# The last two cells of four heads worked in halves of 256 queries, in an attention kernel on eight cores

### Which function is being tuned?

```python
q, k, v = _heads(q, H), _heads(k, H), _heads(x, H)
scores = jnp.einsum('bhtd,bhsd->bhts', q, k) * scale
scores = jnp.where(causal, scores, NEG_INF)
attn = jax.nn.softmax(scores, axis=-1)
y = jnp.einsum('bhts,bhsd->bhtd', attn, v)
e = v[:, :, 1:, :] - y[:, :, :-1, :]
w = jnp.tril(jnp.einsum('bhtd,bhsd->bhts', qa, ka))
y2 = jnp.einsum('bhts,bhsd->bhtd', w, e)
y2 = jnp.concatenate([jnp.zeros_like(y2[:, :, :1, :]), y2], axis=2)
return merge(y) @ W_proj + merge(y2) @ W_proj
```

### Which lines change?

The last two cells are each cut into two cells of 256 queries, so there are 18. A block of a cut cell holds all four heads in one group of scores and one exponential of 128x1024, where a whole cell has two groups of two heads. The units of a cut cell are grouped within its half. The row of maxima of a half is brought by eight transfers instead of four. The work from the last whole cell up to the last cell but one is dealt evenly over the units that are left, not cell by cell. Three blocks, now of the first half of the last cell, are still kept back. The products, the sums and the copies read the new indices; the accumulator is copied out once for both halves of a cell.

```diff
-    cells = [(c, n) for c in range(CPB) for n in range(NQ)]
+    whole = [(c, n, 0, TPC) for c in range(CPB) for n in range(NQ)]
+    SPLIT = [cell[:2] for cell in whole[-2:]]
+    HALF = TPC // 2
+    cells = whole[:-2] + [(*cell, i, i + HALF) for cell in SPLIT for i in (0, HALF)]
     NG = len(cells)
-    blocks = [(g, j) for g, (c, _) in enumerate(cells) for j in range(TPC * (c + 1))]
+    blocks = [(g, j) for g, (c, _, _, end) in enumerate(cells) for j in range(TPC * c + end)]
     first_block = [blocks.index((g, 0)) for g in range(NG)] + [len(blocks)]
     COLS = QH * TPC
     ROWS_STORED = 16 * HALVES * SHARE
+    def rows_stored(g):
+        return ROWS_STORED * (PAIR if is_split(g) else 1)
     NEGATE = 3
-    def cut(c, j):
-        return max(0, P * (j - TPC * c))
+    def queries(g, j):
+        c, _, start, end = cells[g]
+        return P * max(start, j - TPC * c), P * end
+    def count(g, j):
+        t0, t1 = queries(g, j)
+        return t1 - t0
+    def is_diagonal(g, j):
+        return j >= TPC * cells[g][0] + cells[g][2]
+    def is_split(g):
+        return cells[g][:2] in SPLIT
+    first_part = [0]
+    for g, _ in blocks:
+        first_part.append(first_part[-1] + (1 if is_split(g) else SHARE))
+    block_of_part = [b for b in range(len(blocks)) for _ in range(first_part[b + 1] - first_part[b])]
     def units(g):
-        c, _ = cells[g]
+        c, _, start, end = cells[g]
         def diagonal(i, h):
+            if is_split(g):
+                if i == 0:
+                    return []
...
             return [(i, h, c, 0)] + ([(0, h, c, P * (i + 1))] if i == 2 else [])
         found = []
-        for i in range(TPC):
+        for i in range(start, end):
             for pair in range(PAIR):
                 heads = range(SHARE * pair, SHARE * (pair + 1))
                 found += [[(i, h, seg, 0)] for seg in range(c) for h in heads]
                 found += [diagonal(i, h) for h in heads if diagonal(i, h)]
-        assert sum(len(unit) for unit in found) == TPC * QH * (c + 1)
+        assert sum(len(unit) for unit in found) == (end - start) * QH * (c + 1)
         return [("unit", g, unit) for unit in found]
...
-    def work(c, j):
-        return CH - cut(c, j) + (MASK_COLUMNS if j >= TPC * c else 0)
+    def work(g, j):
+        return count(g, j) + (MASK_COLUMNS if is_diagonal(g, j) else 0)
     def order():
         ready = [min(turn_of[g] + 1 + AFTER_TURN, len(peaks)) for g in range(NG)] + [len(peaks)]
         goal = list(ready)
         for g in range(1, NG - 1):
-            c, n = cells[g]
+            c, n = cells[g][:2]
             goal[g] += int(LEAD * n / NQ * (ready[g + 1] - ready[g])) if c + 1 < CPB else 0
+        paced = NG - 2 * len(SPLIT) - 1
+        spans = [sum(work(g, j) for j in range(first_block[g + 1] - first_block[g])) for g in range(paced, NG - 1)]
+        room = len(peaks) - ready[paced]
+        for x in range(1, len(spans)):
+            goal[paced + x] = max(ready[paced + x], ready[paced] + room * sum(spans[:x]) // sum(spans))
         plan, w = [], 0
         for b, (g, j) in enumerate(blocks):
-            columns = [work(cells[g][0], i) for i in range(TPC * (cells[g][0] + 1))]
-            whole = sum(columns[:len(columns) - EARLY]) if g == NG - 2 else sum(columns)
+            columns = [work(g, i) for i in range(first_block[g + 1] - first_block[g])]
+            total = sum(columns[:len(columns) - EARLY]) if g == NG - 2 else sum(columns)
             before = max(ready[g] - w, 0)
-            upto = goal[g] + -(-(goal[g + 1] - goal[g]) * min(sum(columns[:j + 1]), whole) // whole)
+            upto = goal[g] + -(-(goal[g + 1] - goal[g]) * min(sum(columns[:j + 1]), total) // total)
             upto = max(upto, w)
             plan.append((b, range(w, upto), before))
             w = upto
     for b, todo, before in order():
         g, j = blocks[b]
         steps += [("peak", w, 0) for w in todo[:before]]
-        for x in range(3):
-            if x < 2:
-                steps.append(("scores", b, x))
-            elif b:
-                steps.append(("product", b - 1, 0))
-            share = (len(todo) - before + 2 - x) // (3 - x)
+        places = [("scores", b, half) for half in range(first_part[b + 1] - first_part[b])]
+        places += [("product", b - 1, 0)] if b else []
+        for x, place in enumerate(places):
+            steps.append(place)
+            share = -(-(len(todo) - before) // (len(places) - x))
             steps += [("peak", w, 0) for w in todo[before:before + share]]
             before += share
         tile = j - FIRST_EARLY
...
+        def scores_of(tile, g, h, first_column, columns):
+            at = first_column + (CH // 2 * (h // SHARE) if is_split(g) else 0)
+            return tile[:, h % SHARE, at:at + columns]
+        def sums_index(g):
+            return whole.index((*cells[g][:2], 0, TPC))
...
                 def rows(g):
-                    c, n = cells[g]
+                    c, n, start, end = cells[g]
                     sp.wait_ge(peak_read, START + turn_of[g] + 1)
                     for e in range(SHARE):
                         for i in range(HALVES):
                             row, head = HROWS * e + SH + i, PAIR * n
-                            sp.dma_start(qst[c % BUFS][row:row + 1, head:head + PAIR, :
-                                                       ].rearrange("o a (i t) -> o (a i) t", t=P),
-                                         mrow[g % 2][COLS // SHARE * e:COLS // SHARE * (e + 1), i, :]
-                                         ).then_inc(m_loaded[g], 16)
-                for g, (c, n) in enumerate(cells):
+                            if not is_split(g):
+                                sp.dma_start(qst[c % BUFS][row:row + 1, head:head + PAIR, :
+                                                           ].rearrange("o a (i t) -> o (a i) t", t=P),
+                                             mrow[g % 2][COLS // SHARE * e:COLS // SHARE * (e + 1), i, :]
+                                             ).then_inc(m_loaded[g], 16)
+                                continue
+                            for a in range(PAIR):
+                                at = TPC * (PAIR * e + a) + start
+                                sp.dma_start(qst[c % BUFS][row:row + 1, head + a, P * start:P * end
+                                                           ].rearrange("o (i t) -> o i t", t=P),
+                                             mrow[g % 2][at:at + end - start, i, :]).then_inc(m_loaded[g], 16)
+                for g, (c, n, _, _) in enumerate(cells):
...
                 def scores(b, half):
                     g, j = blocks[b]
-                    c, n = cells[g]
-                    t0 = cut(c, j)
-                    wd = CH - t0
-                    diag = j >= TPC * c
+                    c, n = cells[g][:2]
+                    t0, t1 = queries(g, j)
+                    wd, s = t1 - t0, first_part[b] + half
+                    diag = is_diagonal(g, j)
                     if j == 0 and half == 0:
-                        pe.wait_ge(m_loaded[g], ROWS_STORED)
-                    pe.wait_ge(exp_done, START + 2 * b + half - 1)
-                    for e in range(2):
-                        h = 2 * half + e
+                        pe.wait_ge(m_loaded[g], rows_stored(g))
+                    pe.wait_ge(exp_done, START + s - 1)
+                    some = range(QH) if is_split(g) else range(SHARE * half, SHARE * (half + 1))
+                    for h in some:
                         keys = kst[j // TPC][rows_of(h), column(n, h), P * (j % TPC):P * (j % TPC + 1)]
-                        last = nc.tensor.matmul(score[half][:, e, 0:wd], keys,
-                                                qst[c % BUFS][rows_of(h), column(n, h), t0:CH],
+                        last = nc.tensor.matmul(scores_of(score[s % 2], g, h, 0, wd), keys,
+                                                qst[c % BUFS][rows_of(h), column(n, h), t0:t1],
                                                 start=True, stop=not diag)
-                    if diag:
-                        for part in range(2):
-                            for e in range(2):
-                                rows, queries = rows_of(e), slice(HROWS * part, HROWS * (part + 1))
-                                last = nc.tensor.matmul(score[half][:, e, queries], first.pick[part][rows, :],
-                                                        first.mask_kq[rows, :], start=False, stop=(part == 1))
+                        if diag and h % SHARE:
+                            for part in range(2):
+                                for e in (h - 1, h):
+                                    rows = rows_of(e)
+                                    last = nc.tensor.matmul(scores_of(score[s % 2], g, e, HROWS * part, HROWS),
+                                                            first.pick[part][rows, :], first.mask_kq[rows, :],
```

(58 more changed lines are left out.)

### What did one profiled run look like?

The page is one execution under the profiler, slowest core; times in us unless marked ns, Lnnn a source line. Parts: engine busy times, 40 slices in busy tenths (PEclk is TensorE's granted clock), DMA queues, the critical chain, the costliest instruction groups (busy, mean ns, idle before and its releaser), DMA issues. The chain is left out here.

```text
span 560.7 us, 10996 instructions; the slowest of 8 cores (554.8 to 560.7 us)
## 1 busy us (share of the span) xinstructions
PE 493.4 (88%) x4108; PEld 196.5 (35%) x4108; DVE 447.5 (80%) x1178; ACT 326.0 (58%) x412; POOL 51.1 (9%) x106
## 2 busy tenths in 40 slices
PE   0969997887899999999999999999999997877997
PEld 0545765132323223222222231322322222423885
DVE  2478273986989999999999999999999992532774
ACT  1065533464456776577766667777777887664000
POOL 1721000200010100030000000000000000211222
PEclk9989999577879999999999999999999999989999
DMA  7327941053002400000704000000000003312001
GB/s 196 103 76 214 197 142 34 16 83 61 31 20 54 82 20 21 1 19 2 114 2 151 2 0 2 2 1 2 2 0 2 1 1 95 117 36 77 12 20 48
DMA packets 29158, 28.88 MB, mean 52 GB/s; under 512 B 3505, under 2 KB 28338, under 8 KB 29106
## 3 DMA queue, kind: packets, MB, share of 16 engines
q1 hardware_dynamic: 26626, 24.26, 17.9%
q10 hardware_dynamic: 1840, 1.84, 1.1%
q0 software_dynamic: 640, 2.10, 1.0%
HBM read 16.52 MB, written 11.54 MB: 50 GB/s over the span
## 5 line engine op out<-in xcount | busy, mean ns | idle before, releaser
L1317 ACT ACTIVATE prob<-score 128x1024 f32<-128x1024 f32 (+3 forms) x320 | 271.3, 895 | 125.6 <-PE score L1188 68.4
L1342 DVE TENSOR_REDUCE pmax<-slot 128x1 f32<-128x512 f32 x384 | 239.3, 682 | 7.3 <-PE slot L1153 7.1
L1153 PE MATMUL slot<-kst,qst 64*128 64x512 f16 (+3 forms) x640 | 187.8, 365 | 25.7 <-DVE pmax L1337 7.8
L1181 PE MATMUL score<-qst,kst 64*128 64x512 f16 (+3 forms) x640 | 151.8, 356 | 2.5 <-ACT prob L1317 2.1
L1204 PE MATMUL acc<-prob,val 128*17 128x512 f32 (+3 forms) x1280 | 152.7, 549 | 0.2 <-ACT yraw L1298 0.2
L1153 PEld LDWEIGHTS slot<-kst,qst 64*128 64x128 f16 x640 | 50.0, 95 | 207.4 <-DVE pmax L1342 126.7
L1337 DVE CUSTOM_DVE_ANT_0 sums<-slot,mask_qk 128x256 bf16<-128x256 f32 (+3 forms) x256 | 111.0, 485 | 5.0 <-PE slot L1153 2.5
L1181 PEld LDWEIGHTS score<-qst,kst 64*128 64x128 f16 x640 | 38.1, 95 | 22.9 <-ACT prob L1317 11.3
L1188 PE MATMUL score<-mask_kq,pick 64*128 64x64 f16 x512 | 44.4, 195 | 0.0
L1188 PEld LDWEIGHTS score<-mask_kq,pick 64*128 64x128 f16 x512 | 34.9, 99 | 11.4 <-issue 1.8
L1204 PEld LDWEIGHTS acc<-prob,val 128*17 128x17 f32 x1280 | 21.6, 96 | 36.3 <-issue 31.7
(11 more groups left out here) (153 smaller groups left out, 362.8 us busy)
## 6 DMA issues: line engine op xcount, KB each, us to landing
kst<-k_scratch SPq DMA_DIRECT2D x24, 128.0 KB, 4.3
qst<-q_scratch SPq DMA_DIRECT2D x24, 128.0 KB, 6.5
x_all<-x_in SPq DMA_DIRECT2D x4, 512.0 KB, 9.8
xn_scratch<-xn SPq DMA_DIRECT2D x4, 512.0 KB, 5.5
q_scratch<-part SPq DMA_DIRECT2D x8, 256.0 KB, 3.5
k_scratch<-part SPq DMA_DIRECT2D x8, 256.0 KB, 3.2
y_scratch<-yt POOLq DMA_DIRECT2D x8, 256.0 KB, 2.3
earlier_yraw<-y_scratch SPq DMA_DIRECT2D x4, 512.0 KB, 4.5
```

Source lines behind the costliest of these rows:

```text
L1153: last = nc.tensor.matmul(slot[w % SLOTS][:, at:at + wd], qst[c % BUFS][rows_of(h), column(n, h), P * i:P * (i + 1)], kst[seg][rows_of(h), ...
L1181: last = nc.tensor.matmul(score[half][:, e, 0:wd], keys, qst[c % BUFS][rows_of(h), column(n, h), t0:CH], start=True, stop=not diag)
L1317: nc.scalar.activation(prob[(2 * b + half) % (2 * PROBS)][:, :, 0:wd], score[half][:, :, 0:wd], ACT.Exp, scale=by).then_inc(exp_done, 1)
L1342: last = nc.vector.tensor_reduce(dst, src, AX.X, ALU.max)
```

### How long did it take before?

| | |
|---|---|
| median of 3 runs | 563.97 us |
| profiled execution, its own time | 562.38 us |
| its span on the slowest core | 560.7 us |
| spans of the eight cores | 554.8 to 560.7 us |
| granted TensorE clock, whole span, each core | 0.954 to 0.963 |
| PE, DVE, ACT, POOL busy | 493.4, 447.5, 326.0, 51.1 us |
| exponentials, busy | 271.3 us in 320 |
| maxima by TENSOR_REDUCE, busy | 239.3 us in 384 |

### What was expected?

The prediction took TensorE to become the limit of the full stage of maxima. Its terms, 7 + 2.7 - 8.7 = +1.0 us on 563.97, gave 565.0 us, with 560.0 to 569.5 in 8 of 10 cases.

### Did it help?

Run time went up by 1.9%.

The kernel after the change takes 575.36 us (median of 4 runs, 574.39 to 576.42), beside 565.57 us for the kernel before in the same comparison: a ratio of 1.0192, 95% interval 1.014 to 1.0245. It is 1.9% slower. The slowest core's span went from 560.7 to 572.3 us. Two of the eight runs of the changed kernel with all loads early, at 579.36 and 582.34 us, had a granted clock of 0.90 to 0.93 on the cores of one die, where the other runs had 0.95 to 0.97, and are left out of its median.

The account below looks back on a forecast made before the run.

Parts of the forecast that it names:

- which engine would limit: Stage of maxima: with the moved columns TensorE comes to 71.6 us and becomes the limit; ScalarE comes to 65.6 us.
- how much longer: Stage of maxima: 5 to 9 us longer, say 7, with gaps at the changes of engine.
- 7 whole blocks: Moved columns in the stage of maxima: about 1.28 us of TensorE each (0.85 products, 0.43 scores), 9 us.
- the row of maxima: Behind the last unit: eight transfers instead of four take 2.7 us longer, with three blocks of half size as cover.
- first early tile: Behind the stage of maxima: it comes about 1.9 us sooner.
- what the end gives back: Behind the first early tile: 6.8 us gained, from the early tiles and the last blocks.
- the tiles between the two waits for loads: Early tiles, 26.7 us: halves shorten only the tiles between the two awaited loads, by about 3 us.
- the last blocks: End of the kernel: the last blocks take 5.7 us instead of 9.5.

### Why was the prediction wrong?

The forecast was 565.0 us, no change, and the time was 575.36 us, 1.9% above the kernel before.

**The main cause.** The change puts the first half of the last cell among the units of maxima (the score matmuls whose maxima VectorE takes), and the last cell but one in halves. In that stage TensorE works through one list in order and was already busy 62.3 of 66.0 us. With the moved work it is busy 75.0 of 80.0. The stage grew by 14.0 us on all eight cores; 12.7 of that are TensorE's busy time. Two changes to the same stage show that it is this stream: running TensorE's score matmuls twice there (7.5 us more busy time) made it 6.5 us longer, and halving ScalarE's exponentials there (15.9 us less) made it only 1.3 us shorter. It is not so to the end: in the last 13.25 us VectorE sets the length, for with five half blocks taken out of it (136 matmuls down to 81, some 3.8 us of TensorE's work, an estimate from 0.56 us for a product and 0.20 for its scores, 7.5 us over 37 repeats) this stretch became only 1.0 us shorter, with VectorE busy 11.65 of 12.26. The emptied stage behind gave back 2.9 us.

**Right: which engine would limit.** The forecast said that the stage of maxima was full, and that TensorE would become its limit. It did, but for the last stretch.

**Wrong: how much longer (the step that failed).** The forecast had 9 us more for TensorE and a stage 7 us longer; it was 12.7 and 14.0. It put 71.6 us of TensorE's work into a stage of 73.3 us (66.3 and 7), so it left 1.7 us unused, where 3.7 had been unused before and 5.0 were after: some half of the miss. Half of these 5.0 us lie in the last 13.3 us of the stage, where VectorE is the busier engine. The other half of the miss is the price of the work. The forecast priced the moved columns as 7 whole blocks, 0.85 us each for the products and 0.43 for the scores. A block in halves costs TensorE more per column, and the other cell was cut too. On the timeline of the kernel before, core 3, a product of 512 columns starts 0.98 us ahead of what follows it:

```profile
438.91 1.05 PE L1204 MATMUL acc<-prob,val 128*17 128x512 f32 x8
439.89 0.39 PE L1153 MATMUL slot<-kst,qst 64*128 64x512 f16 x1
```

A product of 256 columns, on core 4 after the change, takes 0.56 us to that point, not 0.49:

```profile
473.76 0.63 PE L1256 MATMUL acc<-prob,val 128*17 128x256 f32 x8 [0.30 <-ACT prob L1373]
474.32 0.39 PE L1204 MATMUL slot<-kst,qst 64*128 64x512 f16 x1
```

The stage holds these matmuls of products and of the mask on core 1, the kernel before first (eight matmuls are one product; some are missing from the records):

```profile
L1204 PE MATMUL acc<-prob,val 128*17 128x512 f32 x200 | 26.4, 598 | 0.0
L1188 PE MATMUL score<-mask_kq,pick 64*128 64x64 f16 x40 | 3.5, 190 | 0.0
```

```profile
L1256 PE MATMUL acc<-prob,val 128*17 128x256 f32 x311 | 24.4, 385 | 2.6 <-ACT yraw L1351 1.3 <-ACT prob L1373 0.3
L1256 PE MATMUL acc<-prob,val 128*17 128x512 f32 x104 | 13.7, 598 | 0.0
L1239 PE MATMUL score<-mask_kq,pick 64*128 64x64 f16 x64 | 4.9, 190 | 0.0
```

There are 39 products of 256 columns, so their extra price is some 2.7 us, an estimate from the rows. The forecast's 0.85 us for a whole product was short of the 0.98 in this row too, by 0.9 us over 7 blocks. Counted from each matmul's start to the next one's, idle time left out, the products of the stage take 9.5 us more than before (5.95 in the forecast), the scores 3.0 more, as forecast, the 24 added matmuls of the mask, which the forecast had not priced, 1.1 more, and the units 1.4 less, for which the runs give no reason. The Trainium skill, Perfetto Trace Analysis, section Matmuls, says that larger matmuls are more efficient than smaller ones when they are possible; the 0.56 beside 0.49 us agrees.

**Missed: the loop between TensorE and ScalarE.** A half block has one exponential instead of two, so TensorE's next item, the product, comes up while the exponential before it still runs. Such waits of its weight loads added up to 8.8 us in a window of 32 us. Putting the product two blocks behind halved them and shortened the stage by only 1.6 us, and halving the exponentials on top of that by 1.3 more: the loop is worth some 3 of the 14 us at the most that the runs show.

**Missed: VectorE idles first and is needed later.** The units are dealt evenly by columns. VectorE then idled 11.4 us of the stage and yet was busy all of the 7 us before 477 us, since those units belong to the last half and must be done before its row of maxima. Keeping eight blocks instead of three back behind the last unit shortened the stage by only 1.1 us and made the kernel 2.4 us slower. Whether units dealt earlier would shorten the stage, no run shows.

**Nearly right: the row of maxima.** Behind the last unit its row of maxima has to travel before the last scores can start; the forecast had 2.7 us more for eight transfers instead of four. From VectorE's copy to the scores it was 4.19 us before and 6.15 after on core 1, 1.96 more. The first early tile then came 1.7 us sooner (4.06 us behind the first scores, now 2.32, on core 1), against 1.9 forecast.

**Wrong in size: what the end gives back.** Forecast was 6.8 us behind the first early tile, measured 2.9. The forecast had some 3 us for the tiles between the two waits for loads, and 3.8 for the last blocks. The last blocks gave 3.5 (from the last early tile to the last copy of the sums 13.7 us before, 10.2 after, medians of the cores). The tiles gave nothing: from the first to the last it was 21.0 us before and 21.4 after. Tiles of half the work come up sooner and wait longer for the same two loads, up to 4.34 us where it was 2.40, and TensorE's granted clock in that stretch was 0.90 (core 1 after, 488.0 to 519.7 us) where it was 0.95, a mean of stretches at 2.4 and at 1.2 GHz. With all inputs of the early tiles loaded ahead in both kernels, the same stretch went from 31.14 to 24.1 us, 7.0 us less (tiles 17.45 to 14.2, last blocks 13.7 to 9.9), and the whole kernels took 559.41 and 566.98 us. So both terms have the right size where no load is waited for, but the forecast took the tiles' term with the waits in place, and there the waits, with the clock beside them, ate it: 4.1 us in all.

```profile
476.80:507.90 31.10, 30.14 (x276) 12.29 (x272) 13.31 (x31) 25.10 (x29) 5.86 (x8) 1.00 0.01 3
```

```profile
487.70:512.10 24.40, 23.13 (x260) 12.11 (x256) 13.31 (x31) 13.90 (x16) 5.86 (x8) 0.93 0.10 34
```

These rows are core 1 of the kernel before and of the changed kernel, both with all loads early: TensorE is busy 30.1 of 31.1 and 23.1 of 24.4 us, the busiest engine in both. That it limits this stretch once the loads are out of the way is read from these rows; no run tried it.

**The sum.** Stage +14.0, row of maxima +2.0, first early tile -1.7, end -2.9: 11.4 us. Between the medians of the runs it is 9.8 us; the kernel before ran again beside the later kernels, with medians of 563.87 (11 runs) and 563.49 (7 runs), from which it is 11.5 and 11.9. The 11.6 us between the slowest cores' spans are made up in another way (two different cores, whose closing stages took 49.1 and 51.9 us), so that they come near is partly luck. The forecast's terms were +7, +2.7, -1.9 and -6.8.

The Trainium skill, Perfetto Trace Analysis, section Optimization Strategy, suggests interleaving regimes when the most-contended engine changes from one to the other. By busy time it did change here: VectorE led in the stage of maxima (98%), TensorE behind it (22.52 of 26.70 us in the stretch of the early tiles, core 3 before). Still this interleaving lost time, since TensorE was near its limit in the first stage too (94% busy): moving a block there moved its price with it.

### What carries over to other kernels?

Before moving work into a stage, add up what each engine must do there in its own order, with the start-to-start time of the form that the work will have (here 0.56 us for half a product of 0.98 us), and leave the engine the idle share that it had: some 6% of TensorE's time stayed unused here before and after. Then look at what the emptied stage waits for. Where it is a load, as here, smaller pieces of the other work come up sooner and wait longer, and the loads should be seen to first: here four buffers instead of two gave the kernel before 0.8% by themselves. To tell which of two busy engines sets the length, add work to the one and take work from the other. Do it by stretches: here the answer was another in the last 13 us.

### What did the runs show that was not expected?

- In the stage of maxima an event-to-event time is the same on all eight cores to 0.1 us and mostly 0.02 us, in every kernel, though the cores reach that stage up to 9 us apart, each counted from its own start. Differences of 1 us can be read there from one trace.
- A wait row can be large and worth little: 8.8 us of waits for the exponential were halved to 4.7 us, and the stage got 1.6 us shorter. The waiting instruction is a weight load, which overlaps the matmuls; TensorE's matmuls idled only 5.0 us in the whole stage.
- TensorE's busy time does not follow its work where another engine sets the length: in the last stretch of the stage 136 matmuls made it busy 10.70 us, and 81 matmuls 9.71 us.
